# Six landing places for weight pieces, the vector engine's parts one place later, the output projection's pieces first

## The chip, the cores and the metric

The kernel runs on one NeuronCore of a Trainium2 chip. Its engines run side by side, each through its own list of instructions: the matrix engine (PE, with its weight loads, PEld), the vector engine (DVE), the scalar engine (ACT), GpSimd (POOL), and SyncE (SP), which here issues every DMA. They wait for each other by semaphores. The metric is the device time of one execution in microseconds. The kernel before takes 1666.37 us (median of 3 runs, 1664.38 to 1667.06).

## The reference

Two branches, a Mamba2 layer and a feed-forward layer with ternary weights, act on the same normalised input, and are added to it (cut to what is computed):

```python
xn = layernorm(x)                                # x: 2 x 2048 x 512
xz = xn @ in_proj_w.T;  x_branch, z_branch = split(xz)
x_branch = silu(causal_conv(x_branch, conv_w, 4 taps) + conv_b)
proj = x_branch @ x_proj_w.T                     # X (16 heads x 64), dt, B, C (128 each)
dt = softplus(dt @ dt_proj_w.T + dt_proj_b);  A = -exp(A_log)
Y = ssd(X * dt, A * dt, B, C)                    # scan over the sequence, state 128 x 64 per head
attn = ((Y + X * D) * silu(z_branch)) @ out_proj_w.T

gamma = mean(abs(w));  q(w) = clip(round(w / gamma), -1, 1)      # for w1, w2, w3
ffn = (sigmoid(xn @ q(w1).T) * (xn @ q(w2).T)) @ q(w3).T          # 512 -> 1408 -> 512
return x + attn + ffn
```

A float32 product is made of float16 halves: every operand is split into a high and a low half, and three matmuls (hi*hi, hi*lo, lo*hi) are summed. The ternary weights are exact in eight bits, so they need two matmuls.

## The kernel before

**Blocks and units.** The 4096 rows are worked off in 8 blocks of 512 rows (256 of each sequence). A block has four stages: the branch with the convolution; the projections to B, C and dt; the scan in 8 units; and the feed-forward layer. A unit is one chunk of 128 rows and one half of the 16 heads. In unit u, PE runs in this order: the state's share of the output (`before_chunk`, L539), the transposes of the unit before (`turn_y`, L579), the masked products of the unit (`scan`, L554), the X projection of the next unit (`project_x`, L522), the state update (`update`, L566); after every second unit the output projection (`project_out`, L589), then the z projection of the unit after the next (`project_z`, L432). `turn_y` after an output projection waits until DVE has read that projection's bank (`attn`, L1250). `scan` waits for the low half of the scaled input (`xdt_lo`, L1162), `turn_y` for `y_gated` (L1235); DVE makes both, behind the decay factors (`edc`, `mdc`), for which ACT makes the exponentials (L851, L856).

**The pieces.** Weights of the two last stages are prepared in block 0, beside the units and the first feed-forward layer, in pieces of 128 x 512 float32 (256 KB). `prep` is a text of letters in the order of the work: M takes the sum of magnitudes of one of 33 feed-forward pieces (ACT, L900), O splits one of 8 pieces of the output projection (high half on ACT, L905; low half `wo_lo` on DVE, L1296), T makes the signs of one of 33 pieces (POOL compares, `less`, L1508; DVE subtracts, `q`, L1304), S sums the magnitudes of one of the three weights (DVE, `tsum`, L1279), B makes its scale (PE L664 adds over the partitions, DVE writes three small results from L1283 on). A piece is loaded afresh for M and for T. Each engine calls `aside` at four places of a unit, and each call takes the next two entries of `prep`. The rest of the T follow two by two in the feed-forward stage.

**The ring.** Each piece that is loaded during the units lands in one of four buffers in turn (`ring`: `full0`, `full1`, `raw0`, `raw1`). SP issues the load of piece n when the last reader of piece n - 4 is done (`load_prep`, L291), in one queue with the decay sums (`csl`, L320) and the residual rows (`res`, L299). POOL's `less` has two buffers, so the comparison of T number n waits for the subtraction of T number n - 2.

**DVE's part.** DVE's share of a piece comes in two halves: `prep_first` (S and B) runs at the piece's own place, `prep_second` (O and T) one piece later: of two pieces of a place the first is finished at that place, the second at the next. The fourth place of a unit stands on DVE behind `update` and ahead of the output projection's addition (L1250), the gate (L1107) and the split of the state (L1194). PE has one wait of its own on the pieces: before the first output projection, in unit 2, all 8 `wo_lo`.

Of the kernel before, what the change touches and what calls it, by code (L numbers as in the profile page):

```python
# [64 lines left out]
def mamba_ffn_block(nc, x, w_in, conv_w, conv_b, w_x, w_xdt, w_dt, dt_bias, a_log, d_skip, w_out,  # L65
# [31 lines left out]
    def kinds(text):  # L97
        count = Counter()
        for kind in text.split():
            kind = {"M": "mag", "O": "wout", "S": "sums", "B": "scales", "T": "tern"}[kind]  # L100
            yield kind, count[kind]
            count[kind] += 1

    prep = list(kinds("M M M M M M M M  M M M O S O O O  O O O O M B M M  T M T M T M M M  T M T M T M T S "
                      "M T M B T M M T  M T M T M M M M  M T S T B T " + "T T " * beside_ffn))
    assert Counter(kind for kind, _ in prep) == {"mag": n_ff, "wout": ki, "sums": 3, "scales": 3, "tern": n_ff}
    in_units = sum(map(sum, BESIDE_UNIT))
# [6 lines left out]
    with ctx:  # L114
# [3 lines left out]
              *(f"x_in{n}" for n in range(4)), *(f"res_in{n}" for n in range(4)),  # L118
              *(f"stored{n}" for n in range(4)), *(f"win_in{n}" for n in range(4)),
              *(f"z_in{n}" for n in range(4)), "bc_in", *(f"wx_in{n}" for n in range(8)),  # L120
              *(f"early{n}" for n in range(4)),
              *(f"beside{n}" for n in range(4)), "sums_out", "sums_in0", "sums_in1")}

        def sb(name, shape, dt=F32):
# [77 lines left out]
        wx_stage += [t[:].rearrange("p k t -> p (k t)").bitcast(F32) for t in yt]  # L202
        wx_stage += [z_stage[n // 2][:, (n % 2) * half:(n % 2 + 1) * half] for n in range(8)]
        raw_flat = [r[:].rearrange("p b t -> p (b t)")[:, 0:half] for r in raw]
        ring = [full[0][:], full[1][:], *raw_flat]
        ffn_ring = [*raw_flat, edc[0][:], edc[1][:]]
        bc = slice(di, di + 2 * ns)
        unscale = 1.0 / (S_SCALE * W_SCALE)
# [34 lines left out]
        def landing(kind, n):  # L243

            if kind == "tern" and n >= n_early:
                s, landed = slot(4, n - n_early)
                return ffn_ring[s], D[f"beside{s}"], landed
            s, landed = slot(4, loaded.index((kind, n)))
            return ring[s], D[f"early{s}"], landed


# [1 line left out]
        def sync_program(sp):  # L253
# [9 lines left out]
            def load_prep(kind, n):  # L263
                if kind not in ("mag", "wout", "tern"):
                    return
                place, sem, _ = landing(kind, n)
                if kind == "tern" and n >= n_early:
                    use = n - n_early
                    if use >= 4:
                        sp.wait_ge(S["tern_q"], n - 3)  # L270
                    elif use >= 2:
                        sp.wait_ge(S["m_lo"], at(0, "m_lo", 12 + use))
                    else:
                        sp.wait_ge(S["tern_q"], n_early)
                        sp.wait_ge(S["mag"], n_ff)
                else:
                    use = loaded.index((kind, n))
                    if use >= 4:
                        was, m = loaded[use - 4]
                        if was == "mag":  # L280
                            sp.wait_ge(S["mag"], m + 1)
                        elif was == "wout":
                            sp.wait_ge(S["wout_lo"], m + 1)
                        else:
                            sp.wait_ge(S["tern_q"], m + 1)
                    elif use >= 2:
                        sp.wait_ge(S["conv"], at(0, "conv", 2 * ki - 1))
                    else:
                        sp.wait_ge(S["w2_mm"], 1)
                src = w_out[n * P:(n + 1) * P, :] if kind == "wout" else w_ffn[:, n * half:(n + 1) * half]  # L290
                sp.dma_start(place, src).then_inc(sem, DMA)  # L291
# [723 lines left out]
        def vector_program(dve):  # L1015
# [324 lines left out]

            for b in range(nb):
                cuts = prep_cuts()
                before = [("end", 0)]

                def aside():
                    if b == 0:
                        for kind, n in next(cuts):
                            prep_first(kind, n)
                            prep_second(*before[0])
                            before[0] = (kind, n)  # L1350

                if b == 0:
                    for n in range(3):
# [24 lines left out]
                for u in range(len(units)):  # L1378
                    before_chunk(b, u)
                    aside()  # L1380
                    if u:
                        turn_y(b, u - 1)
                    if u + 1 < len(units):
                        decay(b, u + 1)
                    if u == 0:
                        project_z(b, 1)
                    aside()
                    scan(b, u)
                    aside()
                    if u + 1 < len(units):  # L1390
                        project_x(b, u + 1)
                    add_state(b, u)
                    if u + 1 < len(units):
                        update(b, u + 1)
                    aside()
                    if u and u % 2 == 0:
                        project_out(b, u // 2 - 1)
                    if u + 2 < len(units):
                        project_z(b, u + 2)
                    split_state(b, u)  # L1400
                if b == 0:
                    prep_second(*before[0])
                    before[0] = ("end", 0)
                for m in range(kf):
                    if m:
                        hid_lo(b, m - 1)
# [7 lines left out]
                    if 1 <= m <= 9 and b < nb - 1:  # L1414
                        norm_step(b + 1, m - 1)
                if b == 0:
                    prep_second(*before[0])
                if b < nb - 1:
                    turned(b + 1)
                hid_lo(b, kf - 1)  # L1420
# [184 lines left out]
```

## Time and profile before

| | |
|---|---|
| median of 3 runs | 1666.37 us (1664.38 to 1667.06) |
| profiled execution | 1663.81 us, its span 1662.0 us |
| PE busy | 1600.7 us, 96% of the span |
| DVE, ACT, POOL busy | 1126.5 us, 895.1 us, 540.0 us |
| mean granted TensorE clock | 0.987 |
| block 0: first `scan` to the start of the feed-forward stage | 81.05 to 202.57 us |
| block 1: the same | 318.57 to 405.79 us |

The span runs from the first to the last instruction; a microsecond that PE gains in block 0 moves all later blocks forward. Blocks 1 to 7 prepare no weights and do the same work otherwise, so block 1 shows a block 0 without pieces.

### The profile page before, as it was taken

Reading aid. Unit: us, or ns where it says so; the run is one execution under the profiler, and the core shown is the slowest. Engines: PE = TensorE matmul, PEld = TensorE weight load, DVE = VectorE, ACT = ScalarE, POOL = GpSimd, SP = SyncE. Lnnn points to the kernel's source line nnn. Section 1 sums busy time; section 2 is a strip of 40 time slices with the busy share of each in tenths; the row PEclk is TensorE's granted clock in tenths of the full one; section 3 lists DMA queues with packets and bytes.
Section 4 is the critical chain, followed back from the end, with each engine's and each line's share of the span. In section 5 each row is a group of like instructions: output and inputs, shape, how many; then the busy total and the mean of one; then the engine's idle time right before and its main releaser. Section 6 shows DMA issues by size and latency. Waiting matters only on the chain.

```text
span 1662.0 us, 25592 instructions
## 1 busy us (share of the span) xinstructions
PE 1600.7 (96%) x9430; PEld 785.2 (47%) x9430; DVE 1126.5 (68%) x1812; ACT 895.1 (54%) x1848; POOL 540.0 (32%) x502
## 2 busy tenths in 40 slices
PE   7778899999999999999999999999999999999999
PEld 3333444544444444445444454445444444444544
DVE  7876786687566764687656885568755676467762
ACT  6775526465356644476354663647535565357541
POOL 5236673243033421244121441314303242133320
PEclk9889899999999999999999999999999999999999
DMA  7144340111002110112001110011100111002100
GB/s 259 53 145 158 121 146 13 53 64 51 1 26 59 45 52 1 40 58 58 26 7 46 56 48 26 7 59 55 46 15 26 59 45 52 1 27 71 58 1 26
DMA packets 49277, 89.72 MB, mean 54 GB/s; under 512 B 6112, under 2 KB 7904, under 8 KB 49152
## 3 DMA queue, kind: packets, MB, share of 16 engines
q1 hardware_dynamic: 49152, 88.08, 16.5%
q8 instruction: 75, 1.23, 0.3%
q14 instruction: 50, 0.41, 0.1%
HBM read 79.41 MB, written 8.65 MB: 53 GB/s over the span
## 4 chain that ended last, share of the span: by engine, by line
PE 77%; issue 6%; ACT 6%; DVE 5%; POOL 2%; DMA 1%; SPq 0%; DVEq 0%; ACTq 0%; POOLq 0%
PE bank L612 18%; PE bank L522 13%; PE bank L630 9%; PE bank L416 9%; PE bank L432 8%; PE bank L589 7%; PE bank L442 4%; ACT edc L851 3%; PE bank L554 2%; PE bank L566 2%; PE bank L579 1%; PE bank L539 1%; POOL less L1508 1%; DVE edc L1204 1%; DVE mdc L1210 1%
## 5 line engine op out<-in xcount | busy, mean ns | idle before, releaser
L522 PE MATMUL bank<-wx_hi,arena 128*128 128x512 f16 x1024 | 319.3, 382 | 0.0
L612 PE MATMUL bank<-xt_lo,q 128*128 128x512 f16 x704 | 266.8, 379 | 0.0
L612 PE MATMUL bank<-xt_hi,q 128*128 128x512 f16 x704 | 266.8, 379 | 0.0
L1476 POOL TENSOR_TENSOR xst<-xdt,dst 128x512 f32<-128x512 f32 x64 | 66.8, 1043 | 530.1 <-DVE xdt L1158 530.1
L522 PE MATMUL bank<-wx_lo,arena 128*128 128x512 f16 x512 | 195.7, 382 | 0.0
L630 PE MATMUL bank<-q,arena 128*128 128x512 fp8e4 x704 | 163.2, 380 | 0.0
L851 ACT ACTIVATE edc<-csl,csv 128x128 f32<-128x128 f32 x512 | 155.8, 389 | 0.6 <-DMA csl<-sums 0.6
L522 PEld LDWEIGHTS bank<-wx_hi,arena 128*128 128x128 f16 x1024 | 101.0, 99 | 114.6 <-issue 3.4
L884 ACT CAST arena<-full 128x512 f16<-128x512 f32 x88 | 54.6, 620 | 148.1 <-DVE full L1261 148.1
L1204 DVE TENSOR_TENSOR edc<-edc,gt 128x512 f32<-128x512 f32 x128 | 88.2, 729 | 63.6 <-ACT edc L856 63.5
L1261 DVE SCALAR_TENSOR_TENSOR full<-tnh,bank 128x512 f32<-128x512 f32 x88 | 60.4, 687 | 96.3 <-PE bank L612 95.7
L1497 POOL TENSOR_TENSOR yac<-yac,xs 128x512 f32<-128x512 f32 x64 | 82.1, 1283 | 108.8 <-DVE yac L1223 108.8
L630 PEld LDWEIGHTS bank<-q,arena 128*128 128x128 f16 x704 | 69.1, 98 | 82.1 <-issue 1.0
L612 PEld LDWEIGHTS bank<-xt_hi,q 128*128 128x128 fp8e4 x704 | 69.0, 98 | 82.1
L612 PEld LDWEIGHTS bank<-xt_lo,q 128*128 128x128 fp8e4 x704 | 68.9, 98 | 82.0
L589 PE MATMUL bank<-wo_hi,yt_hi 128*128 128x512 f16 x256 | 97.9, 383 | 6.3 <-DVE wo_lo L1296 5.6
L822 ACT ACTIVATE xdt_hi<-xdt 128x512 f16<-128x512 f32 x64 | 40.3, 630 | 117.6 <-DVE xdt L1158 117.6
L1464 POOL COPY hal<-raw 128x6 f32<-128x6 f32 x64 | 39.2, 613 | 195.1 <-ACT raw L737 194.9
L416 PE MATMUL bank<-xt_hi,win_hi 128*128 128x512 f16 x256 | 97.3, 380 | 2.0 <-DVE win_lo L1076 1.9
L432 PE MATMUL bank<-win_hi,xt_hi 128*128 128x512 f16 x256 | 97.1, 379 | 1.0 <-DVE gate L1107 0.8
L589 PE MATMUL bank<-wo_lo,yt_hi 128*128 128x512 f16 x256 | 97.8, 382 | 0.0
L589 PE MATMUL bank<-wo_hi,yt_lo 128*128 128x512 f16 x256 | 97.8, 382 | 0.0
(202 smaller groups left out, 3563.3 us busy)
## 6 DMA issues: line engine op xcount, KB each, us to landing
csl<-sums SPq DMA_DIRECT2D x128, 256.0 KB, 3.3
raw<-w_ffn SPq DMA_DIRECT2D x34, 256.0 KB, 3.0
res<-x SPq DMA_DIRECT2D x32, 256.0 KB, 4.0
out<-res SPq DMA_DIRECT2D x32, 256.0 KB, 2.0
full<-w_ffn SPq DMA_DIRECT2D x24, 256.0 KB, 3.9
yac<-x SPq DMA_DIRECT2D x16, 256.0 KB, 2.7
gate<-x SPq DMA_DIRECT2D x16, 256.0 KB, 3.2
arena<-w_in SPq DMA_DIRECT2D x4, 512.0 KB, 7.4
```

Of the source, the lines that this page charges most:

```text
L416: i = pe.matmul(bk[:], wt[:, k, m * P:(m + 1) * P], act[:, k, :], start=(n == 1), stop=(n == 3 * kd))
L432: i = pe.matmul(banks[1][:], act[:, k, c * P:(c + 1) * P], wt[:, k, di + hf * half:di + (hf + 1) * half], start=(n == 1), stop=(n == 3 * kd))
L442: i = pe.matmul(bk[:], wt[:, k, col:col + ns], act[:, k, :], start=(n == 1), stop=(n == 3 * ki))
L522: i = pe.matmul(banks[0][:], act[:, k, c * P:(c + 1) * P], wt[:, k, hf * half:(hf + 1) * half], start=(n == 1), stop=(n == 3 * ki))
L589: i = pe.matmul(banks[7][:], act[:, k, :], wt[:, k, :], start=(n == 1), stop=(n == 3 * ki))
L612: i = pe.matmul(banks[2 * (m % 2) + j][:], q12[:, j, m, k, :], part[:, k, :], start=(n == 1), stop=(n == 2 * kd))
L630: i = pe.matmul(banks[c][:], hid[:, m, p, c * P:(c + 1) * P], q3[:, m, :], start=(m == p == 0), stop=(m == kf - 1 and p == 1))
L851: i = act.activation(edc[g][:, cols], csl[g][:, cols], ACT.Relu, scale=-1.0, bias=sml["csv"][:, c, h:h + 1])
L1204: dve.tensor_tensor(by_head(edc[g][:], P), by_head(edc[g][:], P), gt[:, c, :].unsqueeze(1).to_broadcast([P, hpg, P]), ALU.mult).then_inc(S ...
L1261: dve.scalar_tensor_tensor(out=full[m % 2][:], in0=tnh[m % 2][:], scalar=1.0, in1=banks[2 * (m % 2) + 1][:], op0=ALU.add, op1=ALU.mult).th ...
L1476: pool.tensor_tensor(by_head(xst[:], hd), by_head(xdt[:], hd), heads_over(sml["dst"][:, c, :], hf * hph, hph, hd), ALU.mult).then_inc(S["x ...
L1497: pool.tensor_tensor(yac[u % 2][:], yac[u % 2][:], xs[u % 2][:], ALU.add).then_inc(S["y_skip"], 1)
```

## The change

The ring gets two more buffers, the two halves of `q3` in which pieces of the X projection landed at the start (`wx_later`). SP now waits for the reader of piece n - 6. DVE's second halves run one place later, both pieces of a place at the next one, ahead of that place's first halves; and DVE's fourth place stands at the end of the unit. In the text of letters the 8 O come first, one with each M in units 0 and 1; the 14 M ahead of the first T are spread over units 0 to 2. From unit 3 on the letters are the same.

```diff
-    prep = list(kinds("M M M M M M M M  M M M O S O O O  O O O O M B M M  T M T M T M M M  T M T M T M T S "
+    prep = list(kinds("O M O M O M O M  O M O M O M O M  M M M S M M M B  T M T M T M M M  T M T M T M T S "
...
-        ring = [full[0][:], full[1][:], *raw_flat]
+        ring = [full[0][:], full[1][:], *raw_flat, *wx_later]
...
-            s, landed = slot(4, loaded.index((kind, n)))
+            s, landed = slot(6, loaded.index((kind, n)))
...
-                    if use >= 4:
-                        was, m = loaded[use - 4]
+                    if use >= 6:
+                        was, m = loaded[use - 6]
...
+                    elif use >= 4:
+                        sp.wait_ge(S["wx_lo"], use + 1)
...
-                before = [("end", 0)]
+                last = []
 
                 def aside():
                     if b == 0:
-                        for kind, n in next(cuts):
+
+                        now = next(cuts)
+                        for kind, n in last:
+                            prep_second(kind, n)
+                        for kind, n in now:
                             prep_first(kind, n)
-                            prep_second(*before[0])
-                            before[0] = (kind, n)
+                        last[:] = now
...
                     if u + 1 < len(units):
                         update(b, u + 1)
-                    aside()
                     if u and u % 2 == 0:
                         project_out(b, u // 2 - 1)
                     if u + 2 < len(units):
                         project_z(b, u + 2)
                     split_state(b, u)
+                    aside()
```

DVE in unit 2, from the decay factors (`edc`, `mdc`) of unit 3 to its scaled input (`xdt`). Before:

```order
L1204 TENSOR_TENSOR edc<-edc,gt 128x512 x2
L1210 SCALAR_TENSOR_TENSOR mdc<-edc,mdc 128x512 x2
L1296 SCALAR_TENSOR_TENSOR wo_lo<-full,wo_hi 128x512 x2
L1232 SCALAR_TENSOR_TENSOR yac<-bank,yac 128x512
L1235 TENSOR_TENSOR yac<-yac,gate 128x512
L1296 SCALAR_TENSOR_TENSOR wo_lo<-raw,wo_hi 128x512
L1283 TENSOR_SCALAR gam<-bank 128x1
L1287 TENSOR_SCALAR above<-gam 128x1
L1289 TENSOR_SCALAR under<-gam 128x1
L1158 TENSOR_TENSOR xdt<-xs,dt 128x512
```

The same place of the changed kernel (its lines stand two to five numbers further on):

```order
L1206 TENSOR_TENSOR edc<-edc,gt 128x512 x2
L1212 SCALAR_TENSOR_TENSOR mdc<-edc,mdc 128x512 x2
L1281 TENSOR_REDUCE tsum<-asum 128x1
L1234 SCALAR_TENSOR_TENSOR yac<-bank,yac 128x512
L1237 TENSOR_TENSOR yac<-yac,gate 128x512
L1160 TENSOR_TENSOR xdt<-xs,dt 128x512
```

The last three `wo_lo` have left unit 2's middle (the last one now stands at the unit's first place), the first sum has come, and the scale has gone to the end of the unit.

DVE at the end of unit 4, where the second output projection is added to the rows (`res`). Before:

```order
L1162 SCALAR_TENSOR_TENSOR xdt_lo<-xdt,xdt_hi 128x512
L1187 SCALAR_TENSOR_TENSOR state<-bank,state 128x512
L1179 SCALAR_TENSOR_TENSOR xst_lo<-xst,xst_hi 128x512
L1279 TENSOR_REDUCE tsum<-asum 128x1
L1304 SCALAR_TENSOR_TENSOR q<-full,above,less 128x512
L1250 SCALAR_TENSOR_TENSOR res<-bank,res 128x512
L1107 SCALAR_TENSOR_TENSOR gate<-tnh,bank 128x512
L1194 SCALAR_TENSOR_TENSOR state_lo<-state,state_hi 128x512
L1223 SCALAR_TENSOR_TENSOR yac<-bank,ecs 128x512
```

And in the changed kernel:

```order
L1164 SCALAR_TENSOR_TENSOR xdt_lo<-xdt,xdt_hi 128x512
L1189 SCALAR_TENSOR_TENSOR state<-bank,state 128x512
L1181 SCALAR_TENSOR_TENSOR xst_lo<-xst,xst_hi 128x512
L1252 SCALAR_TENSOR_TENSOR res<-bank,res 128x512
L1109 SCALAR_TENSOR_TENSOR gate<-tnh,bank 128x512
L1196 SCALAR_TENSOR_TENSOR state_lo<-state,state_hi 128x512
L1306 SCALAR_TENSOR_TENSOR q<-q,above,less 128x512
L1281 TENSOR_REDUCE tsum<-asum 128x1
L1225 SCALAR_TENSOR_TENSOR yac<-bank,ecs 128x512
L1306 SCALAR_TENSOR_TENSOR q<-full,above,less 128x512
```

The addition now follows `xst_lo` at once; the subtraction of signs and the sum have gone behind the gate and the state.

PE around the first scale (`tsum`). Before, it stands behind unit 2's masked products and ahead of the X projection:

```order
L554 MATMUL bank<-xdt_lo,mdc 128x64
L554 MATMUL bank<-xdt_hi,mdc 128x64
L664 MATMUL bank<-tsum,ones 128x1
L522 MATMUL bank<-wx_hi,arena 128x512
L522 MATMUL bank<-wx_lo,arena 128x512
```

In the changed kernel it stands behind the state update and ahead of the output projection:

```order
L568 MATMUL bank<-xst_hi,arena 128x512
L568 MATMUL bank<-xst_lo,arena 128x512
L568 MATMUL bank<-xst_hi,arena 128x512
L666 MATMUL bank<-tsum,ones 128x1
L591 MATMUL bank<-wo_hi,yt_hi 128x512
```

So PE's first output projection now also waits for DVE's first sum. The second scale keeps its place on PE, ahead of unit 5's masked products.

## Rows read from the trace of the kernel before

**Rows 1.** Stretches: units and feed-forward of blocks 0 and 1; length, busy (count), granted clock

```profile
81.05:199.89 118.84, 93.64 (x555) 46.05 (x555) 87.70 (x130) 79.92 (x200) 61.64 (x43) 0.90 0.46 148
318.57:404.44 85.87, 84.92 (x550) 42.65 (x551) 69.49 (x101) 55.73 (x126) 38.76 (x30) 1.00 0.15 50
202.57:255.13 52.56, 49.56 (x234) 23.94 (x233) 42.99 (x70) 15.99 (x28) 34.72 (x22) 0.97 0.38 116
405.79:453.46 47.67, 47.67 (x232) 22.91 (x231) 26.00 (x47) 16.42 (x28) 2.08 (x3) 1.00 0.07 23
```

**Rows 2.** Stretches: units 0 to 7 of block 0; PE, PEld, DVE, ACT, POOL

```profile
81.05:93.09 12.04, 10.55 (x70) 5.17 (x71) 8.15 (x12) 10.55 (x30) 5.22 (x5) 1.00 0.36 116
93.09:107.84 14.75, 10.56 (x71) 5.14 (x72) 10.16 (x17) 12.09 (x32) 5.21 (x5) 0.97 0.55 185
107.84:134.06 26.22, 20.58 (x96) 9.50 (x97) 18.02 (x28) 13.79 (x33) 9.41 (x7) 0.76 0.43 136
134.06:146.29 12.23, 10.37 (x72) 5.23 (x70) 10.10 (x16) 8.88 (x24) 6.76 (x5) 1.00 0.34 109
146.29:168.53 22.24, 16.47 (x96) 8.18 (x97) 17.47 (x25) 12.90 (x34) 16.59 (x11) 0.92 0.51 174
168.53:180.22 11.69, 11.69 (x72) 6.09 (x72) 8.63 (x16) 8.45 (x21) 4.72 (x4) 0.87 0.38 107
180.22:199.89 19.67, 13.43 (x85) 6.74 (x82) 15.17 (x22) 13.27 (x35) 13.73 (x10) 0.89 0.53 172
199.89:202.57 2.68, 2.68 (x30) 2.04 (x29) 2.30 (x4) 0.60 (x1) 2.68 (x3) 0.53 0.19 74
```

**Rows 3.** Waits of PE, 72 to 206 us; in total, times, longest

```profile
PE bank L579 <- DVE res L1250: 11.4, 2, 6.2
...
PE bank L554 <- issue: 4.8, 3, 2.3
...
PE bank L589 <- DVE yt_lo L1241: 0.6, 1, 0.6
```

**Rows 4.** Instructions of PE in time: start, duration, operation, [idle before <- releaser]

```profile
123.17 0.61 PE L589 MATMUL bank<-wo_hi,yt_hi 128*128 128x512 f16 x1 [5.64 <-DVE wo_lo L1296]
...
167.34 0.48 PE L579 MATMUL bank<-idn,yac 128*128 128x128 f32 x1 [5.13 <-DVE res L1250]
...
198.98 0.47 PE L579 MATMUL bank<-idn,yac 128*128 128x128 f32 x1 [6.25 <-DVE res L1250]
```

**Rows 5.** Stretches: the first output projection of blocks 0 and 1

```profile
123.17:130.39 7.22, 7.22 (x25) 2.86 (x25) 3.25 (x7) 2.49 (x6) 5.51 (x4) 0.71 0.85 270
346.61:351.79 5.18, 5.18 (x26) 2.35 (x24) 4.45 (x7) 1.62 (x3) 2.57 (x3) 1.00 0.01 4
```

**Rows 6.** Instructions of DVE in time, units 0 and 4

```profile
90.63 0.69 DVE L1158 TENSOR_TENSOR xdt<-xs,dt 128x512 f32<-128x512 f32 x1 [0.79 <-ACT xs L816]
...
165.24 1.44 DVE L1304 SCALAR_TENSOR_TENSOR q<-full,above,less 128x512 fp8e4<-128x512 f32 x1 [1.47 <-POOL less L1508]
```

**Rows 7.** Instructions of ACT in time, units 1 and 6

```profile
96.04 0.63 ACT L900 ACTIVATE full<-full 128x512 f32<-128x512 f32 x1 [0.70 <-DMA full<-w_ffn]
...
193.27 0.63 ACT L900 ACTIVATE full<-full 128x512 f32<-128x512 f32 x1 [3.22 <-DMA full<-w_ffn]
```

**Rows 8.** Lines L1296, L1304, L1508, 72 to 206 us: ns min/median/max; idle before

```profile
L1296 DVE SCALAR_TENSOR_TENSOR wo_lo<-raw,wo_hi x4: 675/682/1756, 104.8 to 122.4; 128x512 f16<-128x512 f32 x4
...
L1304 DVE SCALAR_TENSOR_TENSOR q<-raw,above,less x8: 742/744/1671, 135.6 to 205.1; 128x512 fp8e4<-128x512 f32 x8
...
  POOL less L1508: 2.8, 2
...
L1508 POOL TENSOR_SCALAR less<-raw,under x9: 1558/1829/2517, 128.8 to 204.4; 128x512 uint8<-128x512 f32 x9
```

**Rows 9.** Instructions at the end of block 0's feed-forward stage

```profile
247.89 1.10 DVE L1304 SCALAR_TENSOR_TENSOR q<-raw,above,less 128x512 fp8e4<-128x512 f32 x1 [0.38 <-POOL less L1508]
...
249.66 0.33 PE L399 MATMUL bank<-idn,gate 128*128 128x128 f32 x1 [3.00 <-DVE gate L1032]
```

More of the change, by code:

```diff
@@ L120, in mamba_ffn_block @@
               *(f"z_in{n}" for n in range(4)), "bc_in", *(f"wx_in{n}" for n in range(8)),
-              *(f"early{n}" for n in range(4)),
+              *(f"early{n}" for n in range(6)),
               *(f"beside{n}" for n in range(4)), "sums_out", "sums_in0", "sums_in1")}
@@ L1400, in vector_program @@
                     split_state(b, u)
+                    aside()
                 if b == 0:
-                    prep_second(*before[0])
-                    before[0] = ("end", 0)
+                    for kind, n in last:
+                        prep_second(kind, n)
+                    last.clear()
                 for m in range(kf):
@@ L1416, in vector_program @@
                 if b == 0:
-                    prep_second(*before[0])
+                    for kind, n in last:
+                        prep_second(kind, n)
                 if b < nb - 1:
```

## The prediction

> **What bounds the kernel now.** I read the stretches first. The scan of block 0, from its first to its last `scan`, takes 118.84 us and that of block 1, with the same work and no pieces, 85.87 us, where PE is busy for 84.92; the feed-forward stage takes 52.56 and 47.67 [rows 1]. So the pieces cost 32.97 + 4.89 = 37.9 us of the span, all of it in block 0, and no more than that can be won. No engine is full in block 0's scan: DVE is busy for 87.70 of 118.84 us, POOL for 61.64 [rows 1]. What is lost there is waiting.
>
> Unit by unit [rows 2] the excess sits in the units that hold an output projection: unit 2 (26.22 us), unit 4 (22.24), unit 6 (19.67). The list of waits names the cause: PE stood 11.4 us in two pieces for DVE's addition of the output projection, 4.8 us in three pieces before the masked products, and 0.6 us for `yt_lo` [rows 3]. In time, PE's stops are 5.64 us for the last `wo_lo` in unit 2, 5.13 us for the addition in unit 4, and 6.25 us for it in unit 6 [rows 4]. The granted clock falls behind each: the first output projection ran in 7.22 us at 0.71, block 1's in 5.18 us at 1.00 [rows 5], and units 5 and 7, in which PE never stops, show 0.87 and 0.53 [rows 2].
>
> **The change, unit by unit.** All terms are differences against the profiled execution.
>
> Units 0 and 1. They get the eight O, all earlier than before. ACT's load hardly changes: an O replaces an M. On DVE two `wo_lo` of 0.68 us [rows 8] come between unit 0's decay factors and `xdt`. There DVE idled for 0.79 us for ACT [rows 6], which hides one: +0.4 after a little overlap. In unit 1 two stand at the same place where one and a sum stood, so about +0.5; against that ACT no longer waits 0.70 us for a piece [rows 7], because loads now run two pieces further ahead: -0.2 in all. The two `wo_lo` moved to the seam of the units are hidden behind ACT, which makes the next decay factors meanwhile.
>
> Unit 2. The 5.64 us for `wo_lo` go, since the eighth is done at this unit's first place, and with them the half clock of the output projection, 7.22 - 5.18 = 2.04. New is PE's wait for the first sum: DVE makes it only after the decay factors of unit 3, about when PE has finished the state update. I take 0.5 us. Sum: -7.2, which leaves 19.0.
>
> Unit 3. Two `q` instead of three stand ahead of `xdt` (-0.74 by the median [rows 8]), and the three small results of the scale come in at the start of the unit; -0.5.
>
> Unit 4. Here L1250 stood behind a `q` that waited 1.47 us for POOL and then took 1.44 [rows 6], 2.9 us in all. It now follows `xst_lo`. The other wait of a `q` for POOL (2.8 in two, so 1.3 [rows 8]) goes too, since POOL now has a whole place of lead. From the unit's start to PE's `turn_y` it took 167.34 - 146.29 = 21.05 us [rows 2, 4]. PE alone needs 21.05 - 5.13 - 0.63 = 15.3. DVE needs 21.05 - 2.9 - 1.3 = 16.85 or less. So of the 5.13 some 1.3 stay, 0.6 for `yt_lo` go, and the half-clock transposes (about 0.5) go. New: the second sum now stands on DVE behind gate, state split and a `q`, 0.68 + 0.68 + 0.74 + 0.15 = 2.25 after L1250, and PE's scale matmul ahead of unit 5's `scan` waits for it. PE has only the transposes (0.6) to do meanwhile, so 1.65, and about 0.4 for the matmul that now lies on the path. Sum: -5.13 + 1.3 - 0.6 - 0.5 + 2.05 = -2.9. Behind the waiting matmul stands all of unit 5 on PE; DVE meanwhile gets ahead, which unit 6 uses.
>
> Unit 5. The half clock cost (1 - 0.87) x 11.69 = 1.5 us [rows 2]. PE now stands in two short pieces, not in one of 5.13. In unit 3 stops of 12.23 - 10.37 = 1.86 us left the clock at 1.00; in unit 1 stops of 14.75 - 10.56 = 4.19 us were followed by 0.97 and then 0.76 [rows 2]. I take -1.1.
>
> Unit 6. ACT waited 3.22 us for a piece ahead of `xs` [rows 7]; the load waited for the `q` four pieces before. With six buffers it waits for one that is done a place earlier: -3.22. The half-clock transposes -0.5. DVE comes in about 1.3 us ahead of PE, from unit 4's wait: -1.3. One more `q` stands in the unit: +0.74. Sum -4.3. L1250 stays late; even block 1 has no slack at this spot.
>
> Unit 7. The half clock, (1 - 0.53) x 2.68 = 1.3 [rows 2], goes; the third sum now comes behind a `q` and PE waits for it, about 1.4: +0.1.
>
> Feed-forward. PE runs through until the last transposes, which wait 3.00 us for the normalised rows, because DVE stood behind a `q` that waited for POOL [rows 9]. With both `q` a place later that wait on `less` goes. But POOL's next comparison now waits for a `q` of the same place (two `less` buffers), and starts one piece later: at 1.83 us [rows 8] about the same time. I take 0, between -4.9 (block 1's length [rows 1]) and +4.5.
>
> Sum: 0.4 - 0.2 - 7.2 - 0.5 - 2.9 - 1.1 - 4.3 + 0.1 = **-15.7**. The profiled execution took 1663.81 us, so 1648.1; the median of the runs stands 2.56 us above it (1666.37), which gives 1650.7. I predict **1651 us**.
>
> Bounds: unit 2 from -5.6 (the stop alone) to -10.8 (block 1's 15.4 us); units 4 and 5 from 0 to -8; unit 6 from -1.5 to -6.3; units 0, 1 and 3 from +3 (every `wo_lo` there at its longest, 1.76 [rows 8]) to -4; the feed-forward as above. All ends together give +2 and -34.
>
> A rule that speaks against the change: the Trainium skill, GPSIMD Engine Reference, section 1 (Specifications), says that POOL shares its SBUF interfaces with VectorE and contends with vector instructions that have two SBUF inputs. `wo_lo` and `q` are such instructions, and the seam of the units is where POOL multiplies the state. The trace agrees that some run long (`wo_lo` 682 ns at the median, 1756 at most [rows 8]). If all eight were long the sum would be some 4 us smaller, which is the rival below.
>
> **Rivals.** *Long parts.* At the seams DVE's parts lie beside POOL's state multiply. If four more `wo_lo` take 1.76 instead of 0.68, that is 4 x 1.08 = 4.3 us: 1655. For it: `wo_lo` and `q` already vary by more than a microsecond [rows 8]. Against: at the seams ACT has the longer way, so DVE has 1 to 2 us to spare.
>
> *Only unit 2.* The addition in units 4 and 6 stays as late, since DVE's chain from `mdc` to L1250 is the bound there and the sums' new waits eat what the loads give: -7.2, 1659. For it: DVE is busy for 17.47 of 22.24 us in unit 4 [rows 2]. Against: 2.8 us of that unit were waits for POOL.
>
> *Near block 1's pace.* If DVE's parts fit into the idle time of the long units, most of the 37.9 us goes, say 28: 1638. Against: the short units 1, 3 and 5 already have DVE on the path in block 1.
>
> *Slower: the handover turns serial.* POOL's comparison n waits for the `q` n - 2, which is a place later now, and DVE's `q` waits for POOL. Were each feed-forward place two `q`, two comparisons and two handovers in a row, it would be 2 x 0.74 + 2 x 1.83 = 5.15 us [rows 8], where PE needs (47.67 - 5.18) / 11 = 3.9 or less [rows 1, 5]; over nine places +11, and units 3 to 6 give back their 8.8. Then -6.9 + 11 = +4: 1671. It decides from 3.9 + 6.9 / 9 = 4.7 us a place. Against: the first comparison needs only the first `q`, so the two chains overlap.
>
> **How the numbers follow.** Forecast 0.70, with its own range 1645 to 1657; long parts 0.08; only unit 2 0.12; near block 1's pace 0.05; serial handover 0.05. The range 1643 to 1660 holds the first three and leaves out the last two and the ends of the third. A measurement here can tell 0.2%, 3.3 us, from no change. Faster by more than that: 0.70 + 0.08 + 0.05 and 0.07 of "only unit 2", so 0.90; within it 0.05; slower 0.05.
>
> **What would show it.** In the new profile: no wait of PE's L591 (the output projection) for `wo_lo`; unit 2 near 19 us; no stop of PE above 3 us before the transposes; ACT never above 1 us for a piece; new short waits of PE before the scale matmul or the `scan` of unit 5. Wrong would be: unit 4 or 6 still above 21 and 18 us, the feed-forward stage above 55 us, or POOL waiting for `q` in most places.

## The result, and the profile after

The changed kernel takes 1658.58 us (median of 15 runs, 1655.94 to 1663.39); the kernel before, run beside it, 1664.89 us (15 runs, 1662.12 to 1667.06). The ratio is 0.9962, 95% interval 0.9954 to 0.9970: 6.3 us faster, under half of the 15.7 us that the terms of the prediction add up to. The profiled execution took 1656.44 us, 7.4 less than that of before (1663.81).

Stretches of the changed kernel, cut as in [rows 2] but from one `scan` to the next throughout (units 0 to 7, then the feed-forward stage, which [rows 1] gives for before); length, then busy time and count of PE, PEld, DVE, ACT and POOL, granted clock, DMA share and rate:

```profile
80.27:92.54 12.27, 10.55 (x72) 5.18 (x71) 9.26 (x14) 10.27 (x27) 5.21 (x5) 1.00 0.30 108
92.54:108.40 15.86, 10.55 (x70) 5.16 (x71) 11.89 (x19) 12.58 (x32) 5.58 (x5) 0.96 0.50 167
108.40:127.85 19.45, 18.36 (x97) 8.82 (x97) 13.08 (x21) 13.67 (x36) 7.84 (x6) 0.86 0.66 217
127.85:140.09 12.24, 10.36 (x72) 5.25 (x70) 9.72 (x18) 8.87 (x24) 8.56 (x6) 1.00 0.27 69
140.09:160.73 20.64, 16.18 (x97) 7.94 (x97) 17.25 (x26) 14.26 (x38) 14.39 (x11) 0.94 0.55 176
160.73:172.97 12.24, 12.24 (x71) 6.22 (x72) 9.49 (x17) 7.78 (x20) 7.45 (x6) 0.83 0.54 173
172.97:189.23 16.26, 13.17 (x84) 6.48 (x82) 15.09 (x21) 12.27 (x33) 13.25 (x9) 0.99 0.55 178
189.23:193.02 3.79, 2.98 (x31) 1.82 (x30) 3.54 (x6) 0.60 (x1) 3.79 (x3) 0.59 0.00 0
193.02:247.57 54.55, 50.79 (x233) 24.45 (x233) 41.62 (x69) 16.03 (x28) 34.50 (x22) 0.94 0.37 111
```

Against the lengths of [rows 2] the units give +0.2, +1.1, -6.8, 0.0, -1.6, +0.6, -3.4 and +1.1: -8.8 for the units instead of the -15.7 forecast. The feed-forward stage is 54.55 us against 52.56 [rows 1], +2.0, where 0 was forecast. The first `scan` starts 0.8 us earlier (80.27 against 81.05). Together that is 7.6 us, within 0.2 of the 7.4 us between the two executions.

PE's waits in the changed kernel, 71 to 248 us (total, times, longest; its lines stand two further on than in [rows 3]):

```profile
PE bank L581 <- DVE res L1252: 5.4, 2, 3.1
...
PE bank L666 <- DVE tsum L1281: 4.1, 3, 2.2
PE bank L401 <- DVE gate L1034: 3.6, 1, 3.6
PE bank L581 <- DVE yac L1237: 3.1, 1, 3.1
```

The wait of the output projection for `wo_lo` (5.64 us [rows 4]) is not in the list, and the wait for its addition has shrunk from 11.4 us [rows 3] to 5.4. A new one stands there: 4.1 us in three pieces for DVE's sums, ahead of the scale matmuls. The wait for `yac`, in unit 1, has grown from 1.9 us before to 3.1. In time (start, duration, operation, idle before and its releaser):

```profile
118.78 0.35 PE L666 MATMUL bank<-tsum,ones 128*128 128x1 f32 x2 [1.09 <-DVE tsum L1281]
157.50 0.44 PE L581 MATMUL bank<-idn,yac 128*128 128x128 f32 x2 [2.30 <-DVE res L1252]
160.31 0.56 PE L666 MATMUL bank<-tsum,ones 128*128 128x1 f32 x2 [2.15 <-DVE tsum L1281]
188.58 0.33 PE L581 MATMUL bank<-idn,yac 128*128 128x128 f32 x1 [3.09 <-DVE res L1252]
192.80 0.35 PE L666 MATMUL bank<-tsum,ones 128*128 128x1 f32 x2 [0.81 <-DVE tsum L1281]
241.09 0.47 PE L401 MATMUL bank<-idn,gate 128*128 128x128 f32 x1 [3.63 <-DVE gate L1034]
```

At the end of unit 4 the wait for the addition is followed within 3 us by one for a sum. The granted clock is still 1.00 from 157.50 to 158.16 us; while PE stands for the sum it falls to 0.50, the lower of its two levels (1.2 GHz; "half clock" below), and it stays there until 164.75. So unit 5 runs at a mean of 0.83, and though PE is busy for the whole 12.24 us it takes longer than before (11.69 us at 0.87 [rows 2]). In unit 7 the clock is at 0.50 from 188.90 us on, behind the 3.09 us alone: its stop for the sum comes only at its end (191.99 to 192.80), and behind that the clock is 1.00.

Three more places. ACT in unit 1 waits for a piece (and in unit 4 for two more, 1.26 and 1.94 us), and SP's queue shows why it does in unit 1:

```profile
96.08 0.63 ACT L907 ACTIVATE wo_hi<-raw 128x512 f16<-128x512 f32 x1 [1.39 <-DMA raw<-w_out]
```

```profile
88.26 0.33 SPq L293 DMA_DIRECT2D full<-w_out  x1
...
90.19 0.33 SPq L293 DMA_DIRECT2D raw<-w_out  x1
90.57 0.43 SPq L293 DMA_DIRECT2D raw<-w_ffn  x1
```

SP takes its list in order. The load at its head waited for the first `wo_lo`, which DVE now makes a place later (it ends at 88.23 us), and six loads, four pieces and two of the decay sums, then leave within 2.8 us. In all SP waits 28.0 us in eight pieces for `wo_lo`, the longest of 10.7 us, against 14.2 in six, the longest of 4.9, before.

DVE and POOL at the end of unit 4 (POOL's row shows the multiply that lies beside `q`):

```profile
156.77 0.68 DVE L1252 SCALAR_TENSOR_TENSOR res<-bank,res 128x512 f32<-128x512 f32 x1
158.56 1.53 DVE L1306 SCALAR_TENSOR_TENSOR q<-q,above,less 128x512 fp8e4<-128x512 f32 x1
160.01 0.15 DVE L1281 TENSOR_REDUCE tsum<-asum 128x1 f32<-128x11 f32 x1
158.25 1.30 POOL L1497 TENSOR_TENSOR state<-state,dec 128x512 f32<-128x512 f32 x1
```

The sum that PE waits for stands behind this `q`, which took 1.53 us, not the 0.74 of its median [rows 8].

POOL in the first third of the feed-forward stage, changed kernel and then the kernel before:

```profile
201.02 3.10 POOL L1515 TENSOR_SCALAR less<-raw,under 128x512 uint8<-128x512 f32 x2 [5.47 <-DMA raw<-w_ffn]
210.80 3.44 POOL L1515 TENSOR_SCALAR less<-edc,under 128x512 uint8<-128x512 f32 x2 [6.68 <-DVE q L1306]
```

```profile
210.76 3.10 POOL L1508 TENSOR_SCALAR less<-raw,under 128x512 uint8<-128x512 f32 x2 [4.81 <-DMA raw<-w_ffn]
213.84 1.56 POOL L1508 TENSOR_SCALAR less<-edc,under 128x512 uint8<-128x512 f32 x1
```

Before, the third comparison followed the second at once. Now it stands still for 6.68 us, for a `q` that DVE does a whole place later.

### The profile page after: what moved, and what is told of

Same layout as the page of the kernel before. It is cut to its first block, busy times and chain, and to the rows that moved or that the text cites. A ratio compares the mean times of both kernels' runs of the same rounds, so it can differ in the third digit from the quotient of the medians.

```text
span 1654.7 us, 25592 instructions
## 1 busy us (share of the span) xinstructions
PE 1600.2 (97%) x9430; PEld 784.8 (47%) x9430; DVE 1124.7 (68%) x1812; ACT 895.1 (54%) x1848; POOL 541.5 (33%) x502
## 4 chain that ended last, share of the span: by engine, by line
PE 76%; DVE 6%; ACT 6%; issue 5%; POOL 2%; DMA 1%; DVEq 0%; ACTq 0%; POOLq 0%; SPq 0%
PE bank L614 17%; PE bank L524 13%; PE bank L632 9%; PE bank L418 9%; PE bank L434 8%; PE bank L591 7%; PE bank L444 4%; ACT edc L853 3%; PE bank L556 2%; PE bank L568 2%; POOL less L1515 2%; PE bank L541 1%; PE bank L581 1%; DVE mdc L1212 1%; DVE edc L1206 1%
## 5 line engine op out<-in xcount | busy, mean ns | idle before, releaser
L418 PE MATMUL bank<-xt_lo,win_hi 128*128 128x512 f16 x256 | 97.3, 380 | 0.0
L418 PE MATMUL bank<-xt_hi,win_lo 128*128 128x512 f16 x256 | 97.3, 380 | 0.0
L434 PE MATMUL bank<-win_lo,xt_hi 128*128 128x512 f16 x256 | 97.0, 379 | 0.0
```

What stands on the lines that cost most here:

```text
L418: i = pe.matmul(bk[:], wt[:, k, m * P:(m + 1) * P], act[:, k, :], start=(n == 1), stop=(n == 3 * kd))
L434: i = pe.matmul(banks[1][:], act[:, k, c * P:(c + 1) * P], wt[:, k, di + hf * half:di + (hf + 1) * half], start=(n == 1), stop=(n == 3 * kd))
```

## The experiments

All ran in five rounds, beside the kernel before on the same chip. The first three do one part of the change alone; the others repair or undo one part. The theory after the result: order and landing places bring what was forecast, and DVE's later parts take half of it back, through the sums and in the feed-forward stage. Its rivals: a part of the change doesn't do what was forecast of it, or the loss is one of the transfers.

**One: only the new order of letters.**

```diff
-    prep = list(kinds("M M M M M M M M  M M M O S O O O  O O O O M B M M  T M T M T M M M  T M T M T M T S "
+    prep = list(kinds("O M O M O M O M  O M O M O M O M  M M M S M M M B  T M T M T M M M  T M T M T M T S "
```

> The kernel before with the new order of the pieces alone (O first); ring of four, DVE's halves where they were. The change as a whole moved the time by -6.3 us, where -15.7 was forecast. Theory 'sums' (what is missing went into PE's new waits for DVE's sums and the half clock behind them): unit 2 alone gains, about 26.2 to 19.5 us, and nothing else moves, so -5 to -7 us. Theory 'loads' (the order needs the longer ring, since an O frees its buffer only after DVE's part): unit 1 loses what unit 2 gains, 0 to -3 us.

1658.21 us against 1663.92, ratio 0.9965 (0.9953 to 0.9978): -5.7. Unit 2's stretch, and two of PE's waits from 72 to 196 us:

```profile
109.52:130.41 20.89, 19.09 (x96) 8.93 (x97) 13.52 (x23) 13.67 (x36) 9.00 (x7) 0.84 0.53 174
```

```profile
PE bank L579 <- DVE res L1250: 11.5, 2, 6.3
PE bank L664 <- DVE tsum L1279: 1.8, 1, 1.8
```

Unit 2 is 5.3 us shorter, units 4 to 7 are as before, and the additions are as late (11.5 us against 11.4 [rows 3]). The order does what was forecast for unit 2, and little else.

**Two: only the six landing places.**

```diff
-        ring = [full[0][:], full[1][:], *raw_flat]
+        ring = [full[0][:], full[1][:], *raw_flat, *wx_later]
...
-                    if use >= 4:
-                        was, m = loaded[use - 4]
+                    if use >= 6:
+                        was, m = loaded[use - 6]
...
```

> The kernel before with six landing places alone. If the ring is what shortened unit 6 (19.67 to 16.26 us in the changed kernel): the 3.22 us wait of ACT for a piece in unit 6 goes, and -3 to -4 us stay. If DVE's chain would have been as late without that wait: 0 to -1 us.

1657.62 us, 0.9962 (0.9948 to 0.9975): -6.3. Units 4 and 6:

```profile
144.15:164.72 20.57, 16.30 (x97) 8.27 (x98) 16.98 (x25) 12.68 (x34) 16.18 (x11) 0.95 0.49 158
177.24:193.33 16.09, 13.01 (x84) 6.37 (x82) 14.59 (x20) 12.27 (x33) 13.08 (x9) 1.00 0.48 146
```

They are 1.7 and 3.6 us shorter than in [rows 2], as short as in the changed kernel, and ACT waits for no piece. So what the changed kernel gained there came from the landing places; DVE's later parts added nothing to it. Units 1 and 2 are shorter too, by 0.9 and 1.4 us, and unit 5 is 0.8 longer, so the landing places gave more than the 3 to 4 us expected.

**Three: only DVE's halves one place later, with its fourth place at the unit's end.** Four landing places and the old letters.

```diff
-                        for kind, n in next(cuts):
+                        now = next(cuts)
+                        for kind, n in last:
+                            prep_second(kind, n)
+                        for kind, n in now:
                             prep_first(kind, n)
-                            prep_second(*before[0])
-                            before[0] = (kind, n)
+                        last[:] = now
...
                         update(b, u + 1)
-                    aside()
...
                     split_state(b, u)
+                    aside()
...
```

> The kernel before with DVE's second halves one place later and its fourth place at the unit's end, alone; ring of four, old order. Theory 'sums': unit 4's wait for the addition gets shorter, the waits for the sums come in and the feed-forward stage grows by 2 us; in all 0 to +3 us. Rival 'late is what helps': -3 us, because the waits of DVE for POOL go.

1679.36 us, 1.0088 (1.0075 to 1.0102): 15.4 us slower, which neither expectation foresaw. The longest waits of PE and of ACT in the units, and the feed-forward stage:

```profile
PE bank L589 <- DVE wo_lo L1296: 7.9, 1, 7.9
```

```profile
ACT raw L900 <- DMA raw<-w_ffn: 17.4, 5, 5.0
```

```profile
214.15:268.64 54.49, 50.69 (x233) 24.44 (x232) 41.69 (x69) 16.02 (x28) 34.49 (x22) 0.94 0.37 112
```

A half that DVE does later gives its landing place back later, so the loads come later and ACT stands. With four places the units are 12 us longer (133.23 us against 121.52); 2.2 us of PE's waits there are for the sums. The feed-forward stage has landing places of its own, and there the later halves alone show the 2 us (54.49 against 52.56 [rows 1]) that the changed kernel has.

**Four: the changed kernel with the scale matmuls out of PE's way.** The first stands behind unit 2's output projection, the second two letters later, the third behind the first step of the feed-forward stage.

```diff
-                      "M T M B T M M T  M T M T M M M M  M T S T B T " + "T T " * beside_ffn))
+                      "M T M T M M B T  M T M T M M M M  M T S T B T " + "T T " * beside_ffn))
...
                     update(b, u)
-                    aside()
+                    if u not in (2, 7):
+                        aside()
...
                         project_out(b, u // 2 - 1)
+                    if u == 2:
+                        aside()
...
                     if m == 0:
+                        aside()
                         turn_y(b, 7)
```

> The changed kernel with the three scale matmuls moved out of PE's way: the first behind the output projection of unit 2, the second from ahead of unit 5's masked products to behind unit 5's state update (its letter goes two places back), the third behind the first up-projection. Theory 'sums': the three waits (4.1 us) go and the half clock of unit 5 (12.24 us at 0.83) with them, so 4 to 7 us faster than the changed kernel: -10 to -13 us against before. Theory 'DVE's chain' (PE would next wait for xdt_lo or the addition at the same places): 0 to 2 us faster than the changed kernel, -6 to -8 us against before.

1652.3 us, 0.9930 (0.9917 to 0.9942): -11.6, and 5 us better than the changed kernel. Units 2 and 4:

```profile
108.63:125.75 17.12, 17.12 (x97) 8.64 (x98) 13.08 (x21) 13.68 (x36) 7.84 (x6) 0.90 0.78 245
137.99:155.86 17.87, 15.59 (x94) 7.55 (x95) 14.48 (x22) 12.13 (x31) 12.45 (x9) 1.00 0.57 185
```

No wait for a sum is left in PE's list. All units together take 106.52 us against 112.75. Part of unit 4's 2.8 us has only moved: unit 5 now takes 13.65 us against 12.24. And not all of the 6.2 us are the sums' own: unit 1, which the edit doesn't touch, is 0.9 us shorter here (14.92 against 15.86), and the half clock with which unit 2 begins ends at 112.0 us instead of 113.8, which is worth about 1 us and also lies ahead of the first matmul moved. What makes that difference is not shown. The clock still falls early in unit 5, though PE now stands only once ahead of it, for the addition:

```profile
155.37 0.44 PE L581 MATMUL bank<-idn,yac 128*128 128x128 f32 x2 [2.28 <-DVE res L1256]
155.86:169.51 13.65, 12.17 (x74) 6.03 (x72) 11.28 (x18) 9.37 (x25) 7.57 (x7) 0.87 0.64 207
```

**Five: the changed kernel with the halves of the feed-forward stage one piece later, as before.**

```diff
+                before = [("end", 0)]
+
+                def aside_ffn():
+                    if b == 0:
+                        for kind, n in next(cuts):
+                            prep_first(kind, n)
+                            prep_second(*before[0])
+                            before[0] = (kind, n)
...
-                        aside()
+                        aside_ffn()
...
```

> The changed kernel, but in the feed-forward stage DVE's second halves one piece later as in the kernel before. Theory 'late' (the later halves are what eats the gain, in the units and in the feed-forward stage): the stage goes from 54.6 back to 52.5 us, so about -8.3 us against before instead of -6.3. Rival: the stage is longer for another reason (the clock, the pieces' loads): no difference to the changed kernel.

1655.64 us against 1664.51, 0.9945 (0.9933 to 0.9958): -8.9. The feed-forward stage:

```profile
194.56:246.93 52.37, 49.36 (x232) 24.16 (x232) 42.41 (x69) 16.05 (x28) 33.90 (x22) 0.97 0.36 116
```

It is back at 52.4, and POOL waits 6.8 us for `q` in it, not 10.1 (7.2 before). So the 2.0 us come from the later halves.

**Six: the changed kernel with DVE's fourth place back behind the update.**

```diff
                         update(b, u + 1)
+                    aside()
                     if u and u % 2 == 0:
                         project_out(b, u // 2 - 1)
...
                     split_state(b, u)
-                    aside()
```

> The changed kernel with DVE's fourth place back behind the update, ahead of the output projection's addition; halves one place later, ring of six and new order stay. The second sum then comes about 2.2 us earlier on DVE, the addition about 0.9 us later: unit 4 about 1.2 us shorter, in all -7 to -8 us against before. If the addition is what decides in units 4 and 6: 1 to 2 us slower than the changed kernel, -4 to -5 us.

1657.47 us, 0.9958 (0.9946 to 0.9971): -7.0, not told apart from the changed kernel. The units add up to 111.96 against 112.75 us. PE no longer stands for the second sum, and its one stop ahead of unit 5, for the addition, is 3.55 us; unit 5 has 0.82. Where the fourth place stands hardly matters once the loads come early.

**Seven: order and landing places, without the later halves.** The edits of one and two together.

> New order and ring of six together, DVE's halves and its fourth place as in the kernel before. Theory 'late': the two gains measured alone (-5.8 and -6.3 us) add up, -11 to -13 us; the changed kernel lost 5 to 6 of it to the later halves. Rival 'overlap' (order and ring mend the same waits, and the later halves cost nothing once the ring has six): -6 to -8 us, as the changed kernel.

1652.46 us, 0.9924 (0.9910 to 0.9938): -12.05. One and two make -5.7 and -6.3, so they add up. The interval of the change as a whole (0.9954 to 0.9970) lies clear above: the third part takes some 6 us of the 12 away. The two profiled executions differ by 3.8 us only, as the changed kernel's lies 2.1 us under its median. By stretches the changed kernel is 1.6 us longer than seven in unit 1, 0.7 in unit 2, 0.6 in units 6 and 7 together and 2.2 in the feed-forward stage, as long in units 0 and 3 to 5, and its first `scan` starts 1.5 us earlier. Unit 1 of seven, and the load for which SP stood longest in the changed kernel:

```profile
94.07:108.30 14.23, 10.55 (x70) 5.16 (x71) 12.55 (x19) 12.35 (x32) 5.59 (x5) 1.00 0.57 185
84.67 0.33 SPq L293 DMA_DIRECT2D full<-w_out  x1
```

That load leaves 2.9 us after the first `scan` here and 8.0 us after it in the changed kernel (88.26 against 80.27), and ACT waits for no piece. The five kernels with six places, the new order and the later halves (the changed one, four, five, six, ten) all have ACT's wait for a piece in unit 1, 0.45 to 1.48 us, and 14.92 to 15.98 us for the unit; the three without the later halves (seven, eight, nine) have no such wait and 14.23 or 14.24. So the later halves cost 0.7 to 1.8 us there, and the wait for the load and the length of the unit go together.

**Eight: seven, with four's edits, and the normalisation of the next block ahead of the pieces in the feed-forward stage, on DVE and, for its `root`, on POOL.**

```diff
                     ffn_up(b, m)
+                    if 2 <= m <= 9 and b < nb - 1:
+                        norm_step(b + 1, m - 1)
                     if 1 <= m <= beside_ffn:
                         aside()
...
-                    if 1 <= m <= 9 and b < nb - 1:
-                        norm_step(b + 1, m - 1)
+                        if b < nb - 1:
+                            norm_step(b + 1, 0)
...
-                    aside()
                     if m == 5 and b < nb - 1:
                         root(b + 1)
+                    aside()
```

> As e7, with the scale matmuls out of PE's way as in e4 and, in the feed-forward stage, the next block's statistics and normalisation ahead of DVE's pieces (and POOL's power ahead of its comparisons). Theory 'late' with 'sums': unit 2 shorter by the wait for the first sum and half clock (2 to 3.5 us), the 3.0 us before the last transposes gone: -15 to -19 us. If DVE's chain takes over at the same places: -11 to -13 us, as e7.

1654.14 us, 0.9942 (0.9930 to 0.9954): -10.4, short of the -15 to -19 expected. The units take 106.5 us, as hoped, but the feed-forward stage 56.09 against 52.38 in seven. PE waits less ahead of the transposes of the normalised rows (1.2 us instead of 3.0), but 3.7 us for `xt_lo` ahead of the products behind them.

**Nine: seven with four's edits alone. Ten: the changed kernel with four's and five's.**

> The kernel before with the new order of pieces and six landing places, DVE's parts where they were, and the three scale matmuls out of PE's way as in e4_sums. Theory A: the matmuls' waits are a cost of their own whatever DVE's halves do. e8_best, which has the same units, took 106.5 us from the first scan to the feed-forward stage against 109.7 in e7_order_ring, and its feed-forward stage lost 3.7 us only because of the normalisation's place, which stays as before here. So units near 106.5 and a feed-forward stage near 52.4: 1664.5 - 12.3 - 3.2 = about 1649, 15 us under the kernel before. Theory B: with DVE's parts in their old places the sums are made earlier and PE hardly waits for them, so that moving the matmuls brings nothing: units at 109 to 110 and 1652, as e7_order_ring.

> The kernel after with two repairs: the scale matmuls out of PE's way as in e4_sums, and the feed-forward stage's second halves one piece later as in the kernel before (e5_ffn); the later parts of DVE inside the units stay. Theory A: what the later parts cost is the sums' waits with the half clock behind them (e4_sums: 5 us under the kernel after) and 2 us in the feed-forward stage (e5_ffn), and the two add up: units at 106.5, feed-forward stage at 52.4, about 1650, 14 us under the kernel before; then inside the units the later parts cost nothing once the sums are out of the way, and the result equals e9_two_sums within 2 us. Theory B: the later parts cost something inside the units by themselves (unit 0, unit 1): it ends 2 us or more above e9_two_sums, at 1652 or more.

Nine: 1650.99 us against 1664.0, 0.9920 (0.9906 to 0.9933). Ten: 1649.79 us, 0.9912 (0.9899 to 0.9926). The units of nine and of ten from the first `scan` to the feed-forward stage, each with that stage behind it:

```profile
82.10:189.41 107.31, 92.09 (x582) 46.44 (x582) 89.48 (x133) 79.84 (x201) 64.52 (x45) 0.95 0.52 163
189.41:243.40 53.99, 50.68 (x233) 23.93 (x232) 43.11 (x70) 15.84 (x28) 34.84 (x22) 0.95 0.37 113
```

```profile
81.57:188.59 107.02, 92.30 (x582) 46.20 (x582) 87.47 (x132) 80.25 (x201) 65.28 (x45) 0.95 0.52 163
188.59:241.08 52.49, 49.06 (x234) 23.15 (x232) 42.81 (x71) 15.73 (x28) 34.81 (x22) 0.98 0.38 116
```

Ten has the lowest median here, though its interval overlaps those of four, seven and nine: the gains of four (-5.3 by the ratios) and of five (-2.8) over the changed kernel add up to its -8.3. Ten and nine lie within 1.2 us, so inside the units the later halves cost nothing that can be measured once PE doesn't stand in front of the sums, where five against seven, with the sums in PE's way, shows 3.5 us by the ratios (their intervals just overlap). In nine and ten they lose 0.7 us in unit 1 and win 0.9 us in units 4 and 5 together (17.94 + 12.89 us in ten, 20.28 + 11.44 in nine). Nine and seven, without them, are as fast within their intervals. In nine the matmuls' new places won 2.4 us in the units and lost 1.6 in the feed-forward stage (53.99 against 52.38 in seven): PE reaches the stage's last transposes 48.68 us after its start, in seven 47.07, and it begins the stage at half clock, with a mean of 0.64 over the first 2.59 us. That the stage is 1.5 us shorter in ten comes mostly from the clock behind those transposes. PE's work there in nine and in ten, behind stops of 3.00 and 2.98 us:

```profile
238.09:243.40 5.31, 5.31 (x23) 3.16 (x24) 4.79 (x8) 2.67 (x5) 0.19 (x1) 0.68 0.00 0
236.83:241.08 4.25, 3.80 (x24) 2.35 (x24) 4.25 (x8) 2.56 (x5) 0.19 (x1) 1.00 0.00 0
```

Why the clock stayed up in ten is not shown.

## Why the prediction went wrong

The direction was right, and the time lies in the range from 1643 to 1660, but not in the 1645 to 1657 of the forecast itself: a good half of the gain was missing. Forecast and measured (the two profiled executions), by stretch:

| | forecast | measured | short by |
|---|---|---|---|
| units 0, 1 | +0.4, -0.2 | +0.2, +1.1 | 1.1 |
| unit 2 | -7.2 | -6.8 | 0.4 |
| unit 3 | -0.5 | 0.0 | 0.5 |
| unit 4 | -2.9 | -1.6 | 1.3 |
| unit 5 | -1.1 | +0.6 | 1.7 |
| unit 6 | -4.3 | -3.4 | 0.9 |
| unit 7 | +0.1 | +1.1 | 1.0 |
| feed-forward | 0 | +2.0 | 2.0 |

**Held: units 2 and 6.** In unit 2 the wait for `wo_lo` went, and the output projection ran at full clock, in 5.34 us instead of 7.22 [rows 5]:

```profile
119.00:124.34 5.34, 5.34 (x27) 2.42 (x27) 4.05 (x6) 3.02 (x8) 3.39 (x3) 1.00 0.87 302
```

The new wait for the sum was 1.09 us, not 0.5. In unit 6 ACT's 3.22 us [rows 7] went; the addition is still late there, 3.09 us, where 6.25 stood [rows 4]. Experiments one and two show each by itself.

**Failed: the half clock of unit 5 (-1.1) and that of unit 7 (-1.3).** The step was that PE would stand "in two short pieces, not in one of 5.13" and that such pieces leave the clock up. They did not: behind the stop of 2.30 us the clock fell while PE stood for the sum, and unit 5 ran at 0.83 (0.87 before); unit 7 ran at 0.59 behind 3.09 us. The forecast quoted two units as models and took the wrong one: unit 3, where stops of 1.86 us left 1.00, and not unit 1, where stops of 4.19 us were followed by 0.76 [rows 2]; in unit 4 of the changed kernel they were 4.45 us. Unit 5 is 1.7 us short by this. In unit 7 nothing of the 1.3 went, as PE's work there took 2.76 us where it had taken 2.68; the sum's wait and matmul, 0.81 + 0.22 us, came out 0.4 under the 1.4 forecast. Together this is 3.0 us, the largest failed step. The sums' stops are not what keeps the clock down: in experiment four one stop of 2.28 us is followed by 0.87, and in six one of 3.55 us by 0.82, both without a stop for the second sum.

**Mis-sized: the wait for the second sum and the addition ahead of it.** The mechanism in unit 4 is as told; the sizes were not. The stop for the sum is 2.15 us, forecast 1.65, because the `q` ahead of it took 1.53 us. The stop for the addition is 2.30 us, forecast 1.3: from the unit's start to `turn_y` it took 17.41 us (140.09 to 157.50), where the forecast's terms make 16.6 (15.3 + 1.3). Together 1.5 us; the unit as a whole came out 1.3 short. The three sums as a whole were not charged too little: the forecast put about 4 us on them (0.5 + 2.05 + 1.4), and of the 5.3 us by which experiment four is faster than the changed kernel some 4 are theirs by the stretches, as said there.

**Failed: the feed-forward stage at nothing.** The forecast set the wait on `less` that would go against the comparison that would start later, and called them equal. They were not: POOL stood 6.68 us for the later `q`, and the stage lost 2.0 us. Experiments three (+1.9 against the kernel before) and five (-2.2 against the changed kernel) show it to be the later halves. One half of the 2.0 us is lost by the last transposes, which wait 3.63 us instead of 3.00 [rows 9] and start 48.07 us into the stage instead of 47.09; the other half is the clock of PE's work from there on, 6.48 us at 0.55 instead of 5.47 at 0.69. That the way to the late rows leads through POOL's wait is read from the trace, and no run changes that wait alone.

**Not seen: what a later half does to the loads.** The forecast took DVE's later parts for free in units 0 and 1, and weighed them only against POOL. Their first effect is on SP: each landing place comes back a place later. Experiment three shows the price with four places, 15 us in all and 12 in the units. The six places pay for most of it, but in units 0 and 1 the order of SP's list still bunches loads, ACT waits 1.39 us for one where the forecast had a wait of 0.70 go, PE stands 3.1 us for `yac`, and units 0 and 1 come out 1.1 us worse than forecast. Experiment seven, without the later halves, has none of this. Why the same pieces cost 0.7 us in four and ten and 1.3 to 1.8 in the changed kernel, five and six is not shown.

**The rivals.** *Only unit 2* gave 1659 and the time came out there, but by coincidence, not by its mechanism: the addition did come earlier, 5.4 us of waits instead of 11.4, and units 4 and 6 gained 5.0 us. What units 1, 5 and 7 and the feed-forward stage lost, 1.1 + 0.6 + 1.1 + 2.0 = 4.8 us, happens to be as much. *Long parts* did not happen for the eight `wo_lo`; all eight took 0.68 us (two had taken 1.53 and 1.76 before), six of them in these two rows (count, ns min/median/max, first and last start):

```profile
L1298 DVE SCALAR_TENSOR_TENSOR wo_lo<-full,wo_hi x3: 681/684/684, 87.5 to 111.3; 128x512 f16<-128x512 f32 x3
L1298 DVE SCALAR_TENSOR_TENSOR wo_lo<-raw,wo_hi x3: 681/684/686, 89.5 to 112.5; 128x512 f16<-128x512 f32 x3
```

It did happen for the two `q` ahead of the second and third sums, 1.53 and 1.66 us instead of 0.74, 1.7 us together in front of a waiting PE. *Serial handover* foresaw POOL waiting for a `q` of its own place, and in the feed-forward stage it does so (10.1 us in three waits, 7.2 before), but the stage lost 2.0 us, not 11. What did make a kernel slower, experiment three, was another mechanism, the landing places.

**The signs.** The wait of L591 for `wo_lo` is gone, unit 2 is near 19 us, and the new short waits came; units 4 and 6 and the feed-forward stage stayed under the limits named as wrong. But PE still stopped for more than 3 us before transposes, 3.11 in unit 1 and 3.09 in unit 6, and ACT waited more than 1 us for a piece three times.

## What to carry to other kernels

A step that is put off on one engine is paid for where its buffer is handed back and where the next engine in the chain starts: follow both before it is called free, and try the parts of a change alone, since here two parts made 12 us and the third took 6 of them. A tiny matmul that waits for another engine belongs behind work that PE has in hand, not ahead of the next unit: moving three such matmuls, with 4.1 us of waits, made the kernel 5.3 us faster. And a shorter stop need not give the clock back: here unit 5 ran at 0.87 behind one stop of 5.13 us and again at 0.87 behind one of 2.28, so a term for the clock needs a row with stops of the size that will be left.

## What the runs showed of the hardware

How long DVE's parts take goes with what POOL is doing when they begin. In the two traces nine `q` and `wo_lo` of block 0's units began while POOL was inside an instruction on two tensors (the multiply of the state, or the addition `yac<-yac,xs`). Each of them ended 0.54 to 0.56 us after POOL's instruction: eight took 1.26 to 1.76 us, and one that met only POOL's last 0.37 us took 0.93. Five that began 0.16 to 0.28 us ahead of such an instruction kept their 0.68 or 0.74 us, though POOL then ran beside them. Beside a comparison (`less`, one tensor) they took 0.74 to 1.20 us. Two of the changed kernel's, the first beside a comparison, the second beside POOL's addition, whose row stands behind it (it ends at 192.04, the `q` at 192.58):

```profile
143.05 1.20 DVE L1306 SCALAR_TENSOR_TENSOR q<-raw,above,less 128x512 fp8e4<-128x512 f32 x1
190.92 1.66 DVE L1306 SCALAR_TENSOR_TENSOR q<-q,above,less 128x512 fp8e4<-128x512 f32 x1
190.78 1.26 POOL L1504 TENSOR_TENSOR yac<-yac,xs 128x512 f32<-128x512 f32 x1
```

The Trainium skill, GPSIMD Engine Reference, section 1 (Specifications), says that POOL shares its SBUF interfaces with VectorE and contends with vector instructions that have two SBUF inputs. The trace agrees where POOL works on two tensors and began first (1.26 to 1.76 us instead of 0.68 or 0.74); beside a comparison the same DVE instruction often kept its 0.74 us.
